# A gated cross-attention and node-graph kernel: scores as blocks of sixteen 32-row matmuls in four PSUM banks

## The chip, the cores and the metric

The kernel runs on one core of a Trainium2 chip (trn2). The metric is the device time of one execution in microseconds; the median of several executions is compared. Engines: PE is TensorE, DVE is VectorE, ACT is ScalarE, POOL is GpSimd, SP is SyncE, which issues the DMAs.

## What is computed

The input x is 32 sequences of 128 tokens with 256 features. A layernorm of x gives the queries of a cross attention over a second input (16 heads of 16 features, banded: a token sees only those within 64 places). Its output, times a gate, is added to x. A second layernorm of that goes through a graph of six attention nodes (8 heads of 32 features, no band), whose output is normalised and added with another gate. In short:

```
q = heads(LN(x) @ Wq.T + bq); k, v from ctx                 # 16 heads of 16
attn = softmax(where(|i-j| <= 64, q.k / 4, -inf))
x = x + tanh(g0) * (attn v @ Wo.T + bo)
nodes[-1] = LN(x)
for c in range(6):                                          # n = min(c+1, 5)
    q = ew[c,0] * (nodes[c-1] @ We[eq] + be[eq])
    k = ew[c,1] * (nodes[c-n] @ We[ek] + be[ek])
    v = ew[c,2] * (nodes[c-n + n//2] @ We[ev] + be[ev])
    o = mha(q @ Wq[c], k @ Wk[c], v @ Wv[c]) @ Wo[c]        # 8 heads of 32, softmax over 128 keys
    nodes[c] = act_w[c] * o + q
x = x + tanh(g1) * layernorm(nodes[5], ln_g, ln_b)
```

## The kernel before

**Work.** Four sequences are taken in one loop iteration, eight iterations in all. The four are two chains (z = 0 and 1) of two sequences each (256 tokens, TOK). An iteration has stage 0 (CROSS) and stages 1 to 6 (the nodes), then the output. The two chains are half a stage apart, so that one chain's matmuls run while the other waits for its softmax. Before the loop, weights of each edge are multiplied into those of its node (PE's products at L845 and L849), split into a high and a rest part (fp32r) and written to DRAM; in the loop SP reloads `w_in` and `w_out` for each stage.

**Steps.** A step is (kind, chain, stage, part). Each engine has a list of steps and works through it in order; semaphores join them. Every projection (`k`, `v`, `q`, `qh`, `keys`, `cross_out`, `node_out`) is a product of 256 x 256 weights in three passes (high x high, high x rest, rest x high), 12 matmuls of 256 columns by `project` (L822) or `project_rows` (L831); `node_out` has 24, for the edge and the mixed output together. The results go through two PSUM banks, `ps_proj`.

**Attention.** `k` and `quad` on DVE (L774, L784) write a block-diagonal K, `k_blk`: four heads beside one another, each head's rows kept and the others multiplied by zero. A unit is four heads of one sequence: `scores` is one 128x512 matmul over all 128 rows (L963) into one of two banks `ps_score`; in stage 0 a band matmul (L958) goes ahead of it and adds the mask. DVE takes the negative maximum of each head (L790), ACT the exponentials with their sums (L635), four instructions a unit; DVE the reciprocals (L796), POOL multiplies (L561, `scale`), PE transposes the four heads (L973, `turn_p`), DVE copies them to SBUF (L802), and `mix` multiplies with V (L997), 32 output columns a matmul, four matmuls a unit, into one of two banks `ps_out`. ACT and DVE evict it as high and rest parts `o_t` (L644, and L727, `out_rest`). A node stage has four units a chain, stage 0 eight.

**Order.** The tables `BEATS` and `LAG` give the order of each engine: PE's order is written by beats of a half-stage, and the others are shifted against it. In a beat of `node_node`, letters are S scores, D scale, T transposes, M mixing, R out_rest; a prime is the other chain's step.

```python
    "node_node": "S0 T3' k0 M2' v S1 D0 M3' R1' S2 node_out T0 D1 S3 k1 T1 D2 qh M0 T2 D3 R0 M1",
```

Scores of unit u wait for the exps of unit u - 2 (two banks). "Ahead" steps, the next iteration's layernorm, split, keys, q and v of chain 0, are issued at the end of an iteration.

## Time and profile before

| | |
|---|---|
| median of 3 runs | 2040.94 us (2037.89 to 2043.34) |
| profiled execution, span from first to last instruction | 2032.4 us |
| PE busy, of the span | 1907.5 us (94%) |
| DVE busy | 1365.2 us (67%) |
| ACT busy | 1139.7 us (56%) |
| POOL busy | 685.2 us (34%) |
| mean granted TensorE clock | 0.978 of 2.4 GHz |

The page gives the profiled execution by its span alone, 8.5 us under the median of the runs. Busy time is the time in which an engine has an instruction; PE's matmuls overlap, so the start of one to the start of the next is what it costs in the order. A matmul of fp32 data counts two records (x2 in a row is one matmul), and one of fp32r data, or a transpose, one. In the rows L12 is line 12 of the kernel, and a releaser behind the arrow is what ended an idle time.

### The profile page before, as it was taken

Reading aid. Unit: us, or ns where it says so; the run is one execution under the profiler, and the core shown is the slowest. Engines: PE = TensorE matmul, PEld = TensorE weight load, DVE = VectorE, ACT = ScalarE, POOL = GpSimd, SP = SyncE. Lnnn points to the kernel's source line nnn. Section 1 sums busy time; section 2 is a strip of 40 time slices with the busy share of each in tenths; the row PEclk is TensorE's granted clock in tenths of the full one; section 3 lists DMA queues with packets and bytes.
Section 4 is the critical chain, followed back from the end, with each engine's and each line's share of the span. In section 5 each row is a group of like instructions: output and inputs, shape, how many; then the busy total and the mean of one; then the engine's idle time right before and its main releaser. Section 6 shows DMA issues by size and latency. Waiting matters only on the chain.

```text
span 2032.4 us, 45433 instructions
## 1 busy us (share of the span) xinstructions
PE 1907.5 (94%) x14344; PEld 1412.0 (69%) x14344; DVE 1365.2 (67%) x2688; ACT 1139.7 (56%) x4989; POOL 685.2 (34%) x650
## 2 busy tenths in 40 slices
PE   7579999899989999899998999899998999989998
PEld 5556777667766777667776677667776677766776
DVE  2266667766677667776677666776667766677666
ACT  2245655556655565556655566565665566655655
POOL 0043223432254222532244322442225322353224
PEclk7789999999999999999999999999999999999999
DMA  7810213002220221201221022202212012210210
GB/s 253 312 67 32 105 66 118 28 35 102 104 99 8 84 105 68 91 32 70 88 105 54 32 105 105 95 12 84 85 72 106 23 63 105 105 44 33 104 74 12
DMA packets 38320, 166.91 MB, mean 82 GB/s; under 512 B 4528, under 2 KB 13616, under 8 KB 26288
## 3 DMA queue, kind: packets, MB, share of 16 engines
q1 hardware_dynamic: 38064, 163.64, 21.6%
q8 instruction: 144, 2.36, 0.5%
q14 instruction: 112, 0.92, 0.1%
HBM read 143.70 MB, written 19.92 MB: 81 GB/s over the span
## 4 chain that ended last, share of the span: by engine, by line
PE 67%; issue 16%; POOL 11%; DVE 2%; DMA 2%; ACT 1%; POOLq 0%; SPq 0%; DVEq 0%; ACTq 0%
PE ps_proj L822 26%; PE ps_score L963 17%; PE ps_turn L973 8%; POOL probs L561 8%; PE ps_proj L831 7%; PE ps_out L997 6%; PE ps_proj L849 2%; POOL rstd L538 1%; DMA k_blk<-wq_dram 1%; PE ps_score L845 1%; ACT probs L635 1%; DVE neg_max L790 1%; DMA k_blk<-wk_dram 1%; DVE normed_x L759 1%; PE ps_proj L903 1%
## 5 line engine op out<-in xcount | busy, mean ns | idle before, releaser
L635 ACT ACTIVATE probs<-ps_score,neg_max 128x128 f32<-128x128 f32 x2048 | 724.1, 374 | 445.5 <-DVE neg_max L790 442.2
L561 POOL TENSOR_TENSOR probs<-probs,inv_sum 128x512 f32<-128x512 f32 x512 | 545.5, 1066 | 1155.9 <-DVE inv_sum L796 1155.9
L963 PE MATMUL ps_score<-k_blk,qh_t 128*128 128x512 f32 x1024 | 555.9, 625 | 1.3 <-ACT probs L635 1.3
L790 DVE TENSOR_REDUCE neg_max<-ps_score 128x4 f32<-128x512 f32 x512 | 352.3, 688 | 184.2 <-PE ps_score L963 177.9
L802 DVE COPY probs_t<-ps_turn 128x512 f32<-128x512 f32 x512 | 348.8, 684 | 185.9 <-PE ps_turn L973 177.7
L635 ACT ACTIVATION_READ_ACCUMULATOR probs<-ps_score,neg_max 128x1 f32 x2048 | 434.5, 212 | 0.0
L822 PE MATMUL ps_proj<-node_t,w_in 128*128 128x256 f32 x2304 | 380.0, 308 | 0.0
L822 PEld LDWEIGHTS ps_proj<-node_t,w_in 128*128 128x128 f32 x2304 | 303.4, 191 | 56.3 <-issue 53.7
L973 PE MATMUL ps_turn<-ident,probs 128*128 128x128 f32 x2048 | 314.3, 277 | 29.4 <-POOL probs L561 27.5
L973 PEld LDWEIGHTS ps_turn<-ident,probs 128*128 128x128 f32 x2048 | 234.4, 141 | 130.8 <-issue 73.6
L774 DVE SCALAR_TENSOR_TENSOR k_blk<-ps_proj,b_node,own 128x1024 f32<-128x1024 f32 x192 | 243.5, 1268 | 8.6 <-PE ps_proj L822 8.6
L963 PEld LDWEIGHTS ps_score<-k_blk,qh_t 128*128 128x128 f32 x1024 | 166.5, 192 | 55.3 <-issue 49.4
L822 PE MATMUL ps_proj<-node_t,w_out 128*128 128x256 f32 x1152 | 199.7, 308 | 0.0
L644 ACT ACTIVATE o_t<-ps_out,b_node 128x256 fp32r<-128x256 f32 x192 | 91.2, 475 | 192.9 <-PE ps_out L997 192.7
L822 PEld LDWEIGHTS ps_proj<-node_t,w_out 128*128 128x128 f32 x1152 | 155.2, 188 | 36.0 <-issue 36.0
L822 PE MATMUL ps_proj<-o_t,w_out 128*128 128x256 f32 x1152 | 170.3, 283 | 1.7 <-DVE o_t L727 1.7
L997 PE MATMUL ps_out<-probs_t,v_row 128*32 128x128 f32 x3072 | 163.6, 287 | 0.0
L831 PE MATMUL ps_proj<-w_in,node_t 128*128 128x256 f32 x1152 | 160.1, 288 | 0.0
L822 PEld LDWEIGHTS ps_proj<-o_t,w_out 128*128 128x128 f32 x1152 | 150.9, 188 | 3.3 <-DVE o_t L727 3.3
L831 PEld LDWEIGHTS ps_proj<-w_in,node_t 128*128 128x128 f32 x1152 | 143.0, 188 | 12.7 <-issue 12.7
L997 PEld LDWEIGHTS ps_out<-probs_t,v_row 128*32 128x32 f32 x3072 | 61.5, 108 | 118.9 <-issue 94.6
L727 DVE SCALAR_TENSOR_TENSOR o_t<-ps_out,b_node,o_t 128x256 fp32r<-128x256 f32 x192 | 92.8, 483 | 66.7 <-ACT o_t L644 58.0
(83 smaller groups left out, 1525.7 us busy)
## 6 DMA issues: line engine op xcount, KB each, us to landing
w_in<-w_in_dram SPq DMA_DIRECT2D x46, 1536.0 KB, 6.3
w_out<-w_out_dram SPq DMA_DIRECT2D x46, 1024.0 KB, 9.4
w_in_dram<-node_t SPq DMA_DIRECT2D x12, 512.0 KB, 4.8
k_blk<-we_t_dram SPq DMA_DIRECT2D x18, 256.0 KB, 4.2
x_in<-x_dram SPq DMA_DIRECT2D x17, 256.0 KB, 2.7
ctx_t<-ctx_t_dram SPq DMA_DIRECT2D x17, 256.0 KB, 2.9
w_out_dram<-node_t SPq DMA_DIRECT2D x8, 512.0 KB, 6.0
out_dram<-result SPq DMA_DIRECT2D x16, 256.0 KB, 2.2
```

The costliest lines, as they stand in the source:

```text
L561: nc.gpsimd.tensor_tensor(p, p, bcast(inv_sum[:, u % 4, :], G, SEQ), ALU.mult).then_inc(sig("scaled", st), 1)
L635: last = nc.scalar.activation(probs[:, u % 3, j, :], ps_score[u % 2][:, j * SEQ:(j + 1) * SEQ], ACT.Exp, bias=neg_max[:, u % 4, j:j + 1], ...
L644: nc.scalar.activation(o_t[z][:, HIGH, half, :], ps_out[OUT_OF[st][0] % 2][:, 0:TOK], ACT.Identity, bias=bias[:, half:half + 1]).then_inc( ...
L727: nc.vector.scalar_tensor_tensor(out=o_t[z][:, REST, half, :], in0=ps_out[out_due(0, z, st.stage, half) % 2 ^ 1][:, 0:TOK], scalar=bias[:, ...
L774: nc.vector.scalar_tensor_tensor(out=k_blk[z][:, G * half:G * half + G, :], in0=keys, scalar=b_node[:, c, WK, half:half + 1], in1=bcast(ow ...
L790: nc.vector.tensor_reduce(neg_max[:, u % 4, :], ps_score[u % 2][:].rearrange("p (h k) -> p h k", h=G), AX_X, ALU.max, negate=True).then_in ...
L802: nc.vector.tensor_copy(probs_t[:, u % 2].rearrange("p h q -> p (h q)"), ps_turn[u % 2][:]).then_inc(sig("pt_ready", st), 1)
L822: last = nc.tensor.matmul(ps[:, col:col + TOK], w[:, i, k, half * P:(half + 1) * P], src[:, j, k, :], start=(start and n == 0), stop=(stop ...
L831: last = nc.tensor.matmul(ps[:, b * D:(b + 1) * D], src[:, i, k, b * SEQ:(b + 1) * SEQ], w[:, j, k, :], start=(n == 0), stop=(n == len(ter ...
L963: nc.tensor.matmul(ps_score[u % 2][:].rearrange("p (h k) -> p h k", h=G), qh_t[z][:, half, b * SEQ:(b + 1) * SEQ], k_blk[z][:, place:place ...
L973: last = nc.tensor.transpose(ps_turn[u % 2][:, j * P:(j + 1) * P], probs[:, u % 3, j, :], ident[:])
L997: last = nc.tensor.matmul(ps_out[n % 2][row:row + 32, b * SEQ:(b + 1) * SEQ], v, probs_t[:, u % 2, j, :], start=start, stop=stop)
```

## The change

Lines of the changed kernel are those of its own file.

**Scores.** `k_blk` and its DVE steps `quad` and the masking in `k` are gone. `k_t` keeps K once, in two copies by turns of stages (in stage 0: copy e has the rows of every second head, others zero, since heads are 16 rows there). One `scores` step now makes four units: sixteen matmuls over 32 rows each, 128 columns; the four strips j write to four banks `ps_score[j]`, the four places i in a bank are (half, sequence). A unit is now one bank: strip j, all four (half, sequence). The softmax step is a kind of its own, `soft` (X in the orders), one a bank. The next `scores` step waits for the exps of all four.

**Mixing.** One `mix` step a stage and chain (M), 16 matmuls (32 in stage 0), after all four (eight) transposed units are in SBUF (`probs_t` has room for them, per chain); one bank `ps_out`, which the next `mix` gets when `out_rest` of the one before is done. One bank `ps_turn` in place of two: four for scores, two for projections, one, one.

**Projections.** `k` is one step of two halves; `node_out` is split into `edge` (opens the bank) and `node_out` (adds the mixed part). `v_row` has two copies. `x_bias` is gone: the bias is added to `x_in` in place, so x is loaded after `cross_out`, not before.

**Orders.** `ORDERS` replaces the beats: one list of steps for each engine, written out. A token is kind, part, "/", chain, stage: S0/04 is scores of chain 0 in stage 4. In stage 0 the blocks of both chains alternate: S0/00, S0/10, S1/00, S1/10, where all units of chain 0 came first before.

```diff
-UNITS_OF = {s: 2 * N_HEADS // G for s in range(1, STAGES)} | {CROSS: 2 * A_HEADS // G}
...
+PROJ_BANKS, TURN_BANKS = 2, 1
...
-        k_blk = per_chain("k_blk", [P, 2 * G, TOK])
+        k_t = per_chain("k_t", [P, 2, KT, TOK])
...
-        ps_score = [bank(f"ps_score{i}") for i in range(2)]
-        ps_turn = [bank(f"ps_turn{i}") for i in range(2)]
-        ps_out = [bank(f"ps_out{i}") for i in range(2)]
+        ps_score = [bank(f"ps_score{i}") for i in range(G)]
+        ps_turn = [bank(f"ps_turn{i}") for i in range(TURN_BANKS)]
+        ps_out = bank("ps_out")
...
                 elif st.kind == "scores":
-                    u = number(st)
-                    b, half, place = unit_of(st)
-                    if u < 2:
-                        pe.wait_ge(of_body["exp_done"], it * TOTAL["exp_done", False])
-                    else:
-                        pe.wait_ge(*at("exp_done", it, of_unit("scores", u - 2)))
+                    u, e = UNITS.index((z, st.stage, G * st.part)), st.part if st.stage == CROSS else st.stage % 2
+                    if u:
+                        pe.wait_ge(*at("exp_done", it, of_unit("soft", u - 1)))
...
-                    nc.tensor.matmul(ps_score[u % 2][:].rearrange("p (h k) -> p h k", h=G),
-                                     qh_t[z][:, half, b * SEQ:(b + 1) * SEQ],
-                                     k_blk[z][:, place:place + G, b * SEQ:(b + 1) * SEQ],
-                                     start=(st.stage != CROSS), stop=True).then_inc(sig("scored", st), 1)
+                    for i in range(G):
+                        half, own_seq = i // PAIR, slice(i % PAIR * SEQ, (i % PAIR + 1) * SEQ)
+                        for j in range(G):
+                            rows_j = slice(32 * j, 32 * j + 32)
+                            last = nc.tensor.matmul(ps_score[j][:, i * SEQ:(i + 1) * SEQ], qh_t[z][rows_j, half, own_seq],
+                                                    k_t[z][rows_j, e, half, own_seq], start=(st.stage != CROSS), stop=True,
+                                                    skip_group_check=True)
+                    last.then_inc(sig("scored", st), 1)
...
                 elif st.kind == "mix":
+                    n = MIXES.index(st)
+                    if n:
+                        before = MIXES[n - 1]
+                        pe.wait_ge(*at("out_taken", it, Step("out_rest", before.z, before.stage, 0)))
...
+                    pe.wait_ge(*at("pt_ready", it, Step("turn_p", z, st.stage, units_of(st.stage) - 1)))
+
+                    for i in range(G):
+                        half, b = i // PAIR, i % PAIR
+                        for e in range(units_of(st.stage) // G):
+                            for j in range(G):
...
                 elif st.kind == "k":
-                    nc.vector.scalar_tensor_tensor(
-                        out=k_blk[z][:, G * half:G * half + G, :], in0=keys, scalar=b_node[:, c, WK, half:half + 1],
-                        in1=bcast(own[:, 8:12], G, TOK), op0=ALU.add, op1=ALU.mult).then_inc(sig("dve_took", st), 1)
+                    nc.vector.tensor_tensor(k_t[z][:, st.stage % 2], ps[:].rearrange("p (k t) -> p k t", k=KT),
+                                            bcast(b_node[:, c, WK], KT, TOK), ALU.add).then_inc(sig("dve_took", st), 1)
```

The regular period of the new orders (chain 0 in stage 4, chain 1 in stage 4, up to stage 5):

```
pe:  S0/04 edge/14 node_out/14 k/14 T0/04 qh/14 v/04 T1/04 S0/14 T2/04 v/14 T3/04 M/04 T0/14 edge/05 T1/14
     node_out/05 T2/14 k/05 T3/14 qh/05 M/14 S0/05
act: X0/04 node_out/14 X1/04 X2/04 qh/14 X3/04 v/04 X0/14 X1/14 v/14 M/04 X2/14 X3/14 node_out/05 qh/05 M/14
dve: X0/04 X1/04 D0/04 X2/04 node_out/14 k/14 D1/04 X3/04 T0/04 D2/04 T1/04 D3/04 X0/14 T2/04 X1/14 T3/04 D0/14
     X2/14 X3/14 D1/14 T0/14 R/04 D2/14 T1/14 D3/14 T2/14 node_out/05 k/05 T3/14 R/14 X0/05
```

And stage 0 on PE, up to the first scores of stage 1:

```
pe:  S0/00 turn/10 keys/10 q/10 T0/00 T1/00 S0/10 T2/00 v/10 T3/00 T0/10 T1/10 S1/00 T2/10 T3/10 T4/00 T5/00
     T6/00 S1/10 T7/00 M/00 T4/10 T5/10 cross_out/01 T6/10 T7/10 M/10 turn/01 cross_out/11 qh/01 k/01 v/01 S0/01
```

PE, a regular stage before, from the second scores of a unit's beat to the fourth: scores, transposes and mixing are single units between the projections.

```order
L963 MATMUL ps_score<-k_blk,qh_t 128x512
L969 REGISTER_ALU
L973 MATMUL ps_turn<-ident,probs 128x128 x4
L892 REGISTER_ALU
L822 MATMUL ps_proj<-node_t,w_in 128x256 x6
L997 MATMUL ps_out<-probs_t,v_row 32x128 x4
L868 REGISTER_ALU
L831 MATMUL ps_proj<-w_in,node_t 128x256 x12
```

PE, the same place of the changed kernel, from the scores of chain 1 in a regular stage to the mixing of chain 0.

```order
L927 MATMUL ps_score<-k_t,qh_t 128x128 x16
L933 REGISTER_ALU
L939 MATMUL ps_turn<-ident,probs 128x128 x4
L784 MATMUL ps_proj<-w_in,node_t 128x256 x12
L939 MATMUL ps_turn<-ident,probs 128x128 x4
L948 REGISTER_ALU
L959 MATMUL ps_out<-probs_t,v_row 32x128 x16
```

What moved: four score matmuls of 512 columns became sixteen of 128 in one place, and the four mixing groups of four matmuls one of sixteen behind the last transposes.

DVE before, a piece of a regular stage: one `out_rest` half (L727) between single maxima (L790).

```order
L774 SCALAR_TENSOR_TENSOR k_blk<-ps_proj,b_node,own 128x1024
L789 REGISTER_ALU
L790 TENSOR_REDUCE neg_max<-ps_score 128x4
L796 RECIPROCAL inv_sum<-row_sum 128x4
L725 REGISTER_ALU
L727 SCALAR_TENSOR_TENSOR o_t<-ps_out,b_node,o_t 128x256
```

DVE in the changed kernel, around `out_rest` of chain 1 and the first maxima of chain 0.

```order
L741 TENSOR_TENSOR k_t<-ps_proj,b_node 128x512
L754 COPY probs_t<-ps_turn 128x512
L686 REGISTER_ALU
L689 SCALAR_TENSOR_TENSOR o_t<-ps_out,b_node,o_t 128x256 x2
L745 REGISTER_ALU
L746 TENSOR_REDUCE neg_max<-ps_score 128x4 x2
```

What moved: both halves of `out_rest` stand together ahead of the first maximum of a new score block, and K is one addition of 512 columns in place of two masked broadcasts of 1024.

## Rows read from the trace of the kernel before

**Rows 1.** The page: busy us, share of the span, instructions.

```profile
span 2032.4 us, 45433 instructions
PE 1907.5 (94%) x14344; PEld 1412.0 (69%) x14344; DVE 1365.2 (67%) x2688; ACT 1139.7 (56%) x4989; POOL 685.2 (34%) x650
```

**Rows 2.** Windows of one iteration: cross, stages 1, 2, last.

```profile
core 0: us, PE busy (x) PEld busy (x) DVE busy (x) ACT busy (x) POOL busy (x), PEclk, DMA share, GB/s
598.30:646.70 48.40, 45.41 (x312) 30.67 (x310) 38.84 (x77) 29.66 (x142) 23.44 (x22) 1.00 0.09 29
646.70:680.10 33.40, 31.06 (x228) 21.94 (x225) 21.79 (x45) 16.77 (x75) 10.26 (x10) 0.95 0.13 48
680.10:709.10 29.00, 29.00 (x236) 22.06 (x232) 18.98 (x36) 18.24 (x79) 7.83 (x9) 1.00 0.24 92
...
796.20:837.00 40.80, 36.17 (x293) 27.53 (x290) 28.05 (x65) 21.15 (x86) 18.39 (x18) 0.98 0.26 99
```

**Rows 3.** Line L958: ns min/median/max, first and last start us.

```profile
L958 PE MATMUL ps_score<-band_r,ident_r x128: 392/496/1415, 117.7 to 1835.4; 128*128 128x512 f32 x128
```

**Rows 4.** The chain through one half-stage: start us, us, what.

```profile
1015.90 0.44 PE ps_turn L973 x4
1016.33 0.86 PE ps_score L963 x2
...
1018.34 1.43 PE ps_proj L822 x12
1019.77 0.36 PE ps_out L997 x8
1020.13 0.59 PE ps_turn L973 x4
...
1021.07 1.05 PE ps_score L963 x2
...
1027.53 2.87 PE ps_proj L822 x24
1030.40 0.44 PE ps_turn L973 x4
```

**Rows 5.** Timeline of PE in cross attention: start us, us.

```profile
626.08 1.07 PE L997 MATMUL ps_out<-probs_t,v_pad 128*32 128x128 f32 x16
627.08 0.50 PE L958 MATMUL ps_score<-band_r,ident_r 128*128 128x512 f32 x1
627.42 1.02 PE L963 MATMUL ps_score<-k_blk,qh_t 128*128 128x512 f32 x2
```

**Rows 6.** Timeline of the weight loads before the loop.

```profile
38.81 0.75 PEld L845 LDWEIGHTS ps_score<-be_col,k_blk 128*128 128x128 f32 x6
```

**Rows 7.** Timelines of ACT, DVE and POOL in regular stages.

```profile
1018.48 0.37 ACT L635 ACTIVATE probs<-ps_score,neg_max 128x128 f32<-128x128 f32 x1 [1.71 <-DVE neg_max L790]
1019.87 0.85 ACT L593 ACTIVATE qh_t<-ps_proj,b_node 128x256 f32<-128x256 f32 x2
...
1014.43 0.18 DVE L796 RECIPROCAL inv_sum<-row_sum 128x4 f32<-128x4 f32 x1 [0.68 <-ACT probs L635]
1014.69 1.04 POOL L561 TENSOR_TENSOR probs<-probs,inv_sum 128x512 f32<-128x512 f32 x1 [1.14 <-DVE inv_sum L796]
...
1016.37 0.69 DVE L802 COPY probs_t<-ps_turn 128x512 f32<-128x512 f32 x1 [1.76 <-PE ps_turn L973]
1016.98 0.87 DVE L718 SCALAR_TENSOR_TENSOR node_t<-ps_proj,b_node,node_t 128x256 fp32r<-128x256 f32 x2
1017.76 0.68 DVE L790 TENSOR_REDUCE neg_max<-ps_score 128x4 f32<-128x512 f32 x1
```

**Rows 8.** Groups of instructions: busy us, mean ns.

```profile
L774 DVE SCALAR_TENSOR_TENSOR k_blk<-ps_proj,b_node,own 128x1024 f32<-128x1024 f32 x192 | 243.5, 1268 | 8.6 <-PE ps_proj L822 8.6
L784 DVE TENSOR_TENSOR k_blk<-k_t,own 128x1024 f32<-128x1024 f32 x66 | 88.8, 1366 | 0.0
```

**Rows 9.** DMA issues: KB each, median us to landing.

```profile
x_in<-x_dram SPq DMA_DIRECT2D x17, 256.0 KB, 2.7
```

384 lines of the change are left out of this document (185 added, 199 removed).

## Prediction

> **What bounds the kernel now.** I read the busy shares first: PE 94%, DVE 67%, ACT 56%, POOL 34% [rows 1]. Then stretches of one loop iteration [rows 2]: 48.4 us of cross attention, 33.4 us of stage 1, four regular stages of 29.0 us each (the first stands there), and 40.8 us of the last stage with the next iteration's start. In a regular stage PE is busy for all 29.00 of 29.00 us at full clock, with ACT at 18 to 19 and DVE at 19 to 20. The first band matmul starts at 117.7 us [rows 3], so the loop takes 2032.4 - 117.7 = 1914.7 us, 239.3 an iteration. The chain that ended last is read over one half-stage (one chain's work, 1015.90 to 1030.40, 14.50 us) [rows 4]: all pieces are PE's and they abut. Scores are four pieces, 0.86 or 1.05 each (1.05 right behind a mixing group), 3.82 together; mixing is four of 0.36; transposes 0.44, or 0.59 behind a mixing group. So each step into and out of 32-column work costs the next group some 0.15 to 0.19. Only less PE time shortens the regular stages; and only until the waits between the engines, which PE now covers, come out.
>
> **The score block.** A unit is now one 128x512 matmul, two records of 0.43 us: three quarters of the block-diagonal K are zeros. After, sixteen matmuls (32 records) of 128 columns make four units, four at a time, one in each 32-row strip and its own bank. No row shows 32-row strips. The nearest are the mixing matmuls, 32 columns wide: eight records in 0.36 us, and sixteen records of two strips, eight rounds, in 626.08 to 627.08 = 1.00 us, 0.11 a round beyond start and end [rows 5]. A lone record streams 128 columns in a quarter of the 0.43 of 512, so 0.107: strips run side by side, and small weights load beneath. The weight loads of the new scores are larger: 128 columns. Loads behind 1-column matmuls show their price: six take 0.75 us with 0.19 for one, so (0.75 - 0.19) / 5 = 0.112 each [rows 6]. Bounds for the block:
> - all strips load and stream together: 8 rounds of 0.11 to 0.12 + 0.35 for start, end and the switch = 1.30 us;
> - a load is not hidden behind the stream of its own strip: 8 x 0.107 more = 2.16;
> - loads of all strips follow one another: 32 x 0.112 + 0.35 = 3.93.
> I take 1.30. The row nearest to it is the mixing group, where each strip runs on its own.
>
> The Trainium skill ("TensorE: Matmul & The Clock Gate", section on packing small matmuls) says that loads overlap running matmuls only where the row group differs, and gives 3.07 times for four 32-row strips at 512 columns. By it the four pieces' 3.44 would become 1.12, an estimate from that page, and with 0.35 for switches the block 1.47; the sum would be some 20 us longer in all. No run here shows that figure yet.
>
> **Mixing** becomes one block of 16 matmuls, 8 rounds: 1.00 + 0.13 for the group behind it = 1.13, in place of four times 0.36 plus four penalties of about 0.15, 2.0. In cross attention 32 matmuls, 16 rounds, 2.0 us.
>
> **PE per half-stage**: five products of 12 matmuls (1.43 each; 2.87 for the pair edge and node_out) 7.16 + transposes 4 x 0.44 = 1.76 + 1.30 + 1.13 = 11.35, against 14.50. If PE stayed the bound a stage would be 22.7. It does not stay so quite, because the new score block needs all four banks, so it waits until the last exp of the block before (of the other chain) is done, where now two banks alternate.
>
> **Timetable of a regular stage**, by the new order and durations of [rows 7]: max 0.69 (the next may start after 0.60), four exps 1.39 start to start and 1.50 to the end, reciprocal 0.18, normalising multiply on POOL 1.04, copy of probs 0.69, a projection's eviction in two halves 0.85 on ACT and 0.87 on DVE, each hop 0.03. A result is ready about 0.2 behind its group's end in the chain, since records outlast their slots (scores 1.02 in [rows 5], 0.86 in [rows 4]): a projection's 1.63 from its start, four transposes' 0.63. Times from the start of S0 of chain 0:
> - PE: S0 to 1.30; edge and node_out of chain 1 to 4.16, k to 5.59, T0 6.03; qh waits for DVE's node_out to 6.17, done 7.60; v 9.03, T1 9.47.
> - ACT: exps X0 from 2.40 (DVE's out_rest ran until 1.68); node_out 4.39; X1, X2 until 7.90, qh 8.65, X3 until 10.15.
> - PE: S0 of chain 1 at 10.18 (idle 0.71) to 11.48; T2, v, T3 to 13.79. With one transpose bank and the copy on DVE, the mixing block waits to 14.73 (idle 0.94), ends 15.86.
> - ACT: X0, X1 of chain 1 from 12.23, v, o_t at 15.87, X2, X3 until 19.50. PE: T0, edge, T1, node_out to 19.60, T2, k, T3 to 21.91, qh 23.34, mixing 24.47, and the next S0.
> So 24.5 us against 29.0: 22.7 of work and 1.8 idle. The banks of ps_proj hold: qh of chain 0 wants the bank that DVE leaves at 21.71.
>
> **Cross attention.** A block adds four band matmuls, 0.21 each (0.34 less the penalty, [rows 5]), ready at 2.15; with max 0.72 and four exps 5.67 a block takes 8.6 until the next may start. Three blocks are 25.7, and turn and q of the other chain, in ACT's queue between exps, add 1.3: the fourth block starts at 27.0. Behind it: transposes and copies, mixing of chain 0 at 30.4 to 32.1, its eviction behind the exps 33.4, out_rest 34.3, cross_out 36.0, and its sum on DVE 37.9, moments 39.2, POOL 40.0, normalize 40.8, turn 41.7 (behind mixing of chain 1), the two halves of it 43.6, and qh, k, v on PE: S0 of stage 1 at 48.2. This stretch gains nothing (48.4 now): score time taken from PE here was covered by exps all the same, and now blocks wait on ACT. What that work is worth comes out in **stage 1**, where the new order has only 17.3 us of PE work before S0 of stage 2: worked out the same way 21.3 against 33.4. Stage 2 takes one mixing block and one T more: 26.0. The **last stage**: S0 of chain 1 at 10.2, its last exp 19.1, mixing at 22.1, out_rest to 25.0, last_out 26.7, its eviction 27.5, turn and turn_back, DVE to 30.7, keys, q, v: 35.6 against 40.8.
>
> **Other parts.** DVE loses the K broadcasts, 243.5 + 88.8 us [rows 8], and gains 96 additions of 0.69 and 4 small ones a chain in cross attention: about 240 less. That is off the path now, and in the timetable DVE has gaps, so I price it at nothing beyond what the timetable holds. Exps on ACT stay 2048. SP: x is loaded after cross_out rather than after the bias was added; needed again only behind turn of stage 1, some 5 us later, against 2.7 us for a landing [rows 9]: nothing. The start of the program keeps its length.
>
> **Sum.** 48.2 + 21.3 + 26.0 + 3 x 24.5 + 35.6 = 204.6 an iteration, against 239.3: 34.7 x 8 = 278 less. I add 20 us for the clock: 0.95 over stage 1's 33.4 us [rows 2] is 3.4 us at 1.2 GHz, about one such spell an iteration, and PE is idle more in the cross stretch now, so I assume three, each costing 1.7 us of which half is on the path, 2.5 us x 8. Net 258. The span 2032.4 becomes 1774; the median of the runs is 8.5 above that span, so 1783 us.
>
> **Rivals.**
> 1. *Loads are serial.* The block costs 3.93, 2.63 more. Against the timetable: S0 of chain 0 shifts X3 and so the next block by 2.28 (0.35 are absorbed), and that block adds 2.63: 4.9 a stage, 29.4 us. Six stages 29.5, four cross blocks 10.5: 40 us x 8 = 320, so 2103 us, **slower**. For it: the 0.112 of [rows 6] for loads one behind another. Against: the mixing groups load four strips in the time of one round. It decides from a round of 0.39 us (a block of 3.4) on. The Trainium skill (the same page, section on LDWEIGHTS) says that a load takes as long for 32 rows as for 128, since the columns count; that much the 32 loads would cost if they cannot share, and this is the page's case against the change.
> 2. *A strip's load is not hidden.* Block 2.16: 0.51 + 0.86 a stage, 6 x 1.37 + 3.4 = 11.6 an iteration, 93 in all: 1876.
> 3. *The clock falls often*, since PE would have 32 us of work in the 48 of cross attention (45.4 busy in 48.4 now, [rows 2]): were 15 us of each iteration at 1.2 GHz, 7.5 us lost, less the 2.5 counted, it is 40 us more, 1823; were it 30 us, 100 more, 1883.
> 4. *Nothing comes of it*, 2041 us: the four-bank wait costs all that PE saves. It would have to cost 4.5 us more a stage than the 1.8 of the timetable; ACT, the slowest after PE, has only 18 us of work a stage [rows 2], so I see no place for it.
>
> **How the numbers follow.** Forecast (1740 to 1830) 0.58; rival 2 0.15; rival 3 0.08; rival 1 0.12; rival 4 or within 0.3% 0.02; faster than 1740 (cross blocks overlapping better than I have them) 0.05. The range from 1740 to 1890 leaves out rival 1 and the ends. Faster 0.86, same 0.02, slower 0.12; 0.3% is about what a measurement tells from no change.
>
> **What would show it.** Right: sixteen score matmuls starting four by four, 0.11 to 0.12 us between rounds; regular stages of 24 to 25 us with PE idle before S0 and before mixing, waiting for exps and for the copy; cross stretch near 48. Wrong: loads 0.1 us apart within a round; stages near 29; PE's granted clock far below 0.95; ACT waiting for scores for longer than 2 us at each block.

## The result, and the profile after

| | before | changed |
|---|---|---|
| median of the runs beside one another | 2042.14 us (4 runs, 2037.89 to 2044.29) | 1870.82 us (4 runs, 1868.62 to 1876.81) |
| span of the profiled execution | 2032.4 us | 1866.8 us |
| mean granted TensorE clock | 0.978 | 0.934 |

The ratio is 0.9158, with a 95% interval of 0.9133 to 0.9182: 171 us faster. The forecast was 1783 us, so the direction held and the time lies inside the range of 1740 to 1890, but 88 us of the gain did not come: the time is outside the 1740 to 1830 that stood for the forecast itself, in the part of the range that rivals 2 and 3 had.

The page of the changed kernel, its first rows and its row of the granted clock (each digit a fortieth of the span, in tenths of full speed), for comparison with [rows 1]:

```profile
span 1866.8 us, 49471 instructions
PE 1561.1 (84%) x17416; PEld 1393.9 (75%) x17416; DVE 1139.0 (61%) x2594; ACT 1092.7 (59%) x4955; POOL 670.7 (36%) x650
PEclk8778999899998999899997999979998899989999
```

PE lost 346 us of busy time and is no longer the engine that is always busy: 84% in place of 94%. DVE lost 226 us. The clock's row has an 8 or a 7 every few slices.

The windows of one iteration, cut as in [rows 2] at the first scores of a stage: cross, stage 1, stage 2, a regular stage, the last stretch.

```profile
core 0: us, PE busy (x) PEld busy (x) DVE busy (x) ACT busy (x) POOL busy (x), PEclk, DMA share, GB/s
777.40:832.20 54.80, 40.11 (x437) 33.17 (x436) 34.21 (x85) 27.64 (x140) 21.05 (x21) 0.88 0.05 16
832.20:853.70 21.50, 18.22 (x217) 16.32 (x216) 14.70 (x33) 16.15 (x75) 8.74 (x9) 1.00 0.21 75
853.70:879.40 25.70, 24.37 (x316) 22.45 (x316) 16.55 (x36) 17.07 (x78) 11.57 (x11) 1.00 0.27 104
...
903.60:928.10 24.50, 22.76 (x280) 21.24 (x280) 15.68 (x34) 17.37 (x78) 8.32 (x8) 1.00 0.28 109
...
951.90:993.30 41.40, 32.31 (x335) 29.17 (x335) 25.35 (x63) 20.17 (x85) 16.85 (x16) 0.96 0.31 111
```

The three rows in the middle fit the forecast (21.3, 26.0, 24.5). The first and the last don't. The medians over the eight iterations (the last stretch of the eighth goes to the end of the program), all from the start of the first score record of a stage to the next, and the forecast by the same mark (a cross stretch loses the 1 us of its band matmuls to the stretch before it):

| | forecast | measured | difference |
|---|---|---|---|
| cross | 47.2 | 56.8 | +9.6 |
| stage 1 | 21.3 | 21.4 | +0.1 |
| stage 2 | 26.0 | 25.8 | -0.2 |
| stages 3 to 5 | 24.5 each | 24.2, 24.5, 23.8 | -1.0 |
| last stretch | 36.6 | 41.8 | +5.2 |
| iteration | 204.6 | 218.3 | +13.7 |

The timeline of PE over a regular stage (start us, us, what, and the idle time before with its releaser), which answers to [rows 4]:

```profile
686.32 1.17 PE L927 MATMUL ps_score<-k_t,qh_t 32*128 32x128 f32 x32
687.42 1.69 PE L774 MATMUL ps_proj<-node_t,w_out 128*128 128x256 f32 x12
...
696.65 1.17 PE L927 MATMUL ps_score<-k_t,qh_t 32*128 32x128 f32 x32 [0.73 <-ACT probs L596]
697.75 0.66 PE L939 MATMUL ps_turn<-ident,probs 128*128 128x128 f32 x4
...
701.10 1.08 PE L959 MATMUL ps_out<-probs_t,v_row 128*32 128x128 f32 x32 [0.88 <-DVE probs_t L754]
702.21 0.66 PE L939 MATMUL ps_turn<-ident,probs 128*128 128x128 f32 x4
...
709.73 1.08 PE L959 MATMUL ps_out<-probs_t,v_row 128*32 128x128 f32 x32
710.88 1.17 PE L927 MATMUL ps_score<-k_t,qh_t 32*128 32x128 f32 x32
```

Read against the timetable, from 686.32: scores of chain 1 at 10.33 (forecast 10.18) after 0.73 idle (0.71), mixing of chain 0 at 14.78 (14.73) after 0.88 idle (0.94), the next stage at 24.56 (24.47). The score block takes 687.42 - 686.32 = 1.10 us, less than the 1.30 that I had priced (read record by record, its eight rounds start 0.11 us apart as priced; start, end and switch take 0.2 and not 0.35), and the two waits stand where the timetable put them, released by an exponential and by the copy of probs.

The same timeline over a cross stretch:

```profile
771.66 1.58 PE L784 MATMUL ps_proj<-w_cross,ctx_s 128*128 128x256 f32 x12
776.28 1.19 PE L917 MATMUL ps_score<-band_r,ident_r 128*128 128x512 f32 x4 [3.04 <-issue]
777.41 0.49 PE L927 MATMUL ps_score<-k_t,qh_t 32*128 32x128 f32 x5
778.94 2.08 PE L927 MATMUL ps_score<-k_t,qh_t 32*128 32x128 f32 x27 [1.04 <-issue]
...
789.23 1.19 PE L917 MATMUL ps_score<-band_r,ident_r 128*128 128x512 f32 x4 [0.75 <-ACT probs L596]
790.34 1.17 PE L927 MATMUL ps_score<-k_t,qh_t 32*128 32x128 f32 x32
...
798.05 1.19 PE L917 MATMUL ps_score<-band_r,ident_r 128*128 128x512 f32 x4 [0.57 <-ACT probs L596]
799.18 1.17 PE L927 MATMUL ps_score<-k_t,qh_t 32*128 32x128 f32 x32
800.28 0.66 PE L939 MATMUL ps_turn<-ident,probs 128*128 128x128 f32 x4
801.85 0.63 PE L939 MATMUL ps_turn<-ident,probs 128*128 128x128 f32 x4 [0.92 <-DVE probs_t L754]
804.03 0.66 PE L939 MATMUL ps_turn<-ident,probs 128*128 128x128 f32 x4 [1.55 <-POOL probs L524]
805.57 1.06 PE L939 MATMUL ps_turn<-ident,probs 128*128 128x128 f32 x4 [0.89 <-DVE probs_t L754]
807.51 1.09 PE L939 MATMUL ps_turn<-ident,probs 128*128 128x128 f32 x4 [0.88 <-DVE probs_t L754]
808.25 2.06 PE L917 MATMUL ps_score<-band_r,ident_r 128*128 128x512 f32 x4
810.24 2.09 PE L927 MATMUL ps_score<-k_t,qh_t 32*128 32x128 f32 x32
```

Three things are to be seen that the forecast did not have.
- **The loop's boundary.** Before 776.28 PE sits idle for 3.04 us for "issue", that is, for nothing that the profile shows, and then once more for 1.04 us in the middle of the first score block. The end of the loop body lies at the first of them. By the table's mark the 3.04 belong to the last stretch and the 1.04 to cross attention.
- **The clock.** From 805.57 to 812 every group takes nearly twice its time: transposes 1.06 in place of 0.63, band and scores 812.26 - 808.25 = 4.01 in place of 800.28 - 798.05 = 2.23. So do the 27 score records from 778.94 on (2.08) and the projection behind them (2.91 against 1.66 at 791.86): the clock is at 1.2 GHz from 778.3 to 785.1 and from 805.6 to 812.4. The window's granted clock is 0.88. Ahead of the second fall PE has had, since 800.28, only groups of four transposes with 0.9 to 1.6 us of idle time between them.
- **The queue.** The fourth block (808.25) has no idle time before it: it is not an exponential that it waits for but T6 of chain 0, which stands ahead of it in PE's list and waits for DVE's copy.

From one block's first band matmul to the next, medians over eight iterations: 13.3, 8.8 and 12.1 us, and 24.0 from the fourth to the scores of stage 1. The timetable had 9.9 (the 8.6 of a block and the 1.3 of the other chain's work), 8.6, 8.6 and 21.2. So the block itself was forecast well (8.8 against 8.6, where nothing of the three falls), and the stretch is off by 3.4, 0.2, 3.5 and 2.8.

The DVE group that stands in place of the first of [rows 8], and that of cross attention:

```profile
L741 DVE TENSOR_TENSOR k_t<-ps_proj,b_node 128x512 f32<-128x512 f32 x96 | 65.8, 685 | 4.2 <-PE ps_proj L774 4.2
L735 DVE TENSOR_SCALAR k_t<-ps_proj,b_cross,own 128x256 f32<-128x256 f32 x68 | 32.2, 537 | 17.3 <-PE ps_proj L774 17.0
```

### The profile page after: what moved, and what is told of

The parts are those of the page before. It is cut to its first block, busy times and chain, and to the rows that moved or that the text cites. A ratio compares the mean times of both kernels' runs of the same rounds, so it can differ in the third digit from the quotient of the medians.

```text
span 1866.8 us, 49471 instructions
## 1 busy us (share of the span) xinstructions
PE 1561.1 (84%) x17416; PEld 1393.9 (75%) x17416; DVE 1139.0 (61%) x2594; ACT 1092.7 (59%) x4955; POOL 670.7 (36%) x650
## 4 chain that ended last, share of the span: by engine, by line
issue 47%; POOL 25%; PE 20%; DVE 3%; ACT 3%; DMA 2%; POOLq 1%; SPq 0%; ACTq 0%; DVEq 0%
POOL probs L524 21%; PE ps_proj L774 7%; PE ps_turn L939 4%; PE ps_proj L802 2%; PE ps_score L927 2%; PE ps_out L959 2%; PE ps_proj L784 1%; DMA probs_t<-wq_dram 1%; POOL rstd L501 1%; ACT probs L596 1%; POOL x L509 1%; PE ps_score L798 1%; POOL ctx_s L497 1%; DVE probs_t L754 1%; POOLq L522 1%
## 5 line engine op out<-in xcount | busy, mean ns | idle before, releaser
L596 ACT ACTIVATION_READ_ACCUMULATOR probs<-ps_score,neg_max 128x1 f32 x2048 | 479.0, 234 | 0.0
L939 PE MATMUL ps_turn<-ident,probs 128*128 128x128 f32 x2048 | 333.3, 287 | 92.8 <-POOL probs L524 49.6
L774 PE MATMUL ps_proj<-node_t,w_in 128*128 128x256 f32 x2304 | 310.0, 284 | 17.8 <-DVE node_t L673 11.3
L774 PEld LDWEIGHTS ps_proj<-node_t,w_in 128*128 128x128 f32 x2304 | 281.3, 188 | 29.5 <-DVE node_t L680 16.2
L556 ACT ACTIVATE qh_t<-ps_proj,b_node 128x256 f32<-128x256 f32 x224 | 95.7, 488 | 174.9 <-PE ps_proj L774 174.9
L927 PE MATMUL ps_score<-k_t,qh_t 32*128 32x128 f32 x4096 | 174.1, 308 | 28.3 <-ACT qh_t L556 9.7
L927 PEld LDWEIGHTS ps_score<-k_t,qh_t 32*128 32x128 f32 x4096 | 146.7, 208 | 67.9 <-issue 58.2
L751 DVE RECIPROCAL inv_sum<-row_sum 128x4 f32<-128x4 f32 x512 | 90.1, 176 | 133.2 <-ACT probs L596 128.1
L774 PE MATMUL ps_proj<-o_t,w_out 128*128 128x256 f32 x1152 | 155.6, 284 | 15.0 <-DVE o_t L689 15.0
L774 PE MATMUL ps_proj<-node_t,w_out 128*128 128x256 f32 x1152 | 160.1, 287 | 0.0
L774 PEld LDWEIGHTS ps_proj<-o_t,w_out 128*128 128x128 f32 x1152 | 140.6, 188 | 18.0 <-DVE o_t L689 17.1
L774 PEld LDWEIGHTS ps_proj<-node_t,w_out 128*128 128x128 f32 x1152 | 141.6, 188 | 7.0 <-issue 1.6
L959 PE MATMUL ps_out<-probs_t,v_row 128*32 128x128 f32 x3072 | 103.8, 275 | 16.2 <-DVE probs_t L754 14.0
```

The costliest lines, as they stand in the source:

```text
L556: last = nc.scalar.activation(out[:, h, :], ps[:, h * TOK:(h + 1) * TOK], ACT.Identity, bias=bias[:, h:h + 1])
L596: last = nc.scalar.activation(probs[:, u % 3, i, :], ps_score[j][:, i * SEQ:(i + 1) * SEQ], ACT.Exp, bias=neg_max[:, u % 4, i:i + 1], accu ...
L751: nc.vector.reciprocal(inv_sum[:, u % 4, :], row_sum[:, u % 4, :]).then_inc(sig("inv_ready", st), 1)
L774: last = nc.tensor.matmul(ps[:, col:col + TOK], w[:, i, k, half * P:(half + 1) * P], src[:, j, k, :], start=(start and n == 0), stop=(stop ...
L927: last = nc.tensor.matmul(ps_score[j][:, i * SEQ:(i + 1) * SEQ], qh_t[z][rows_j, half, own_seq], k_t[z][rows_j, e, half, own_seq], start=( ...
L939: last = nc.tensor.transpose(ps_turn[u % TURN_BANKS][:, i * P:(i + 1) * P], probs[:, u % 3, i, :], ident[:])
```

## The experiments

Each kernel is the changed one with the edit shown, but for two that start from the kernel before, as said there. Ratios are against the kernel before on the same chip, with the 95% interval. That kernel's median was between 2042 and 2046 us on the chips used, so a difference of 4 us between two changed kernels says nothing. "At 1.2 GHz" is time at the lower of the clock's two levels, by the granted clock.

### One strip after the other

```diff
-                    for i in range(G):
-                        half, own_seq = i // PAIR, slice(i % PAIR * SEQ, (i % PAIR + 1) * SEQ)
-                        for j in range(G):
+                    for j in range(G):
+                        for i in range(G):
+                            half, own_seq = i // PAIR, slice(i % PAIR * SEQ, (i % PAIR + 1) * SEQ)
```

> The changed kernel with the two loops of the score block swapped: all four matmuls of a 32-row strip, then those of the next strip. The same matmuls, banks and waits. Theory 1 (the gain is PE's score time, and it comes from four strips running side by side): consecutive matmuls now share a strip, so 32 records follow one another at 0.112 us, a block takes about 3.8 us instead of 1.10, 2.7 more; by the timetable 5.0 a regular stage (29.6 us) and 41 an iteration, about 2200 us, slower than the kernel before. Theory 2 (the gain comes from DVE's relief and the new order, score time being covered): not above 1900. Between the two if loads or streams of one strip overlap partly.

Measured: 2161.78 us (before 2046.49; ratio 1.0562, 1.0520 to 1.0605). PE's timeline of this kernel:

```profile
760.55 2.81 PE L927 MATMUL ps_score<-k_t,qh_t 32*128 32x128 f32 x32
763.29 1.69 PE L774 MATMUL ps_proj<-node_t,w_out 128*128 128x256 f32 x12
...
788.06 2.81 PE L927 MATMUL ps_score<-k_t,qh_t 32*128 32x128 f32 x32
```

The block takes 763.29 - 760.55 = 2.74 us in place of 1.10, and the stage 788.06 - 760.55 = 27.5 in place of 24.56. The timetable's slope was that each stage pays twice the block's growth, less 0.35: 2 x 1.64 - 0.35 = 2.93, and 2.95 was measured. So the gain of the change hangs on the order of two loops: the same sixteen matmuls, strip after strip, leave the kernel 5.6% slower than before. The Trainium skill ("TensorE: Matmul & The Clock Gate", the section on packing small matmuls) says that weight loads slip under a running matmul only where the row group is another one. The block's time agrees in direction (1.10 us against 2.74), but the single records of this trace don't: in both orders the records of one strip start 0.107 to 0.112 us apart, the time of one load in [rows 6], where a load and a stream of 0.107 behind one another would take 0.22. So a strip's loads are hidden behind its own matmuls too. What the order decides is how many strips run side by side. Alternating, all four do, their records 7 to 12 ns apart within a round. Strip after strip, a strip's first record starts beside the fifth of the eight of the strip before, 0.55 us after that one's start: 3 x 0.55 and eight rounds of 0.11 for the last strip make 2.5 of the 2.74.

The stages explain only part of the loss. Cross attention is 71.3 us in place of 56.8, of which the four blocks are 4 x 1.64 = 6.6, and PE is at 1.2 GHz for 57 us an iteration, where the changed kernel has 24.

### The kernel before, with a light K

The kernel before, with the K eviction of L774 writing the keys of one head of the four. It leaves out the keys of the other three.

> The kernel before with its masked eviction of K on DVE in the node stages writing one head instead of four (256 columns instead of 1024, some 0.8 us less, 192 times); it leaves out the keys of three heads of four, the scores are still multiplied in full. Theory 1 (PE bounds the kernel before, DVE's relief alone is worth nothing): within 6 us of the kernel before, 2041. Theory 2 (DVE is a bound of its own in both kernels): up to 0.8 x 4 a stage less, 1900 to 2000.

Measured: 2040.94 us (before 2043.20; ratio 0.9991, 0.9966 to 1.0017). Its page:

```profile
span 2051.9 us, 45433 instructions
...
PE 1923.4 (94%) x14344; PEld 1421.7 (69%) x14344; DVE 1221.7 (60%) x2688; ACT 1140.1 (56%) x4989; POOL 685.7 (33%) x650
```

DVE's busy time falls by 143 us and the kernel's time by nothing that is clear of the interval: with PE at 94%, this work of DVE was covered.

### DVE's work put back

The addition that evicts K is done four times in place of once (each repeat waits for the one before).

```diff
-                    nc.vector.tensor_tensor(k_t[z][:, st.stage % 2], ps[:].rearrange("p (k t) -> p k t", k=KT),
-                                            bcast(b_node[:, c, WK], KT, TOK), ALU.add).then_inc(sig("dve_took", st), 1)
+                    ks = [s for s in ORDER["dve"] if s.kind == "k"]
+                    for n in range(4):
+                        if n:
+                            dve.wait_ge(k_again, it * (3 * len(ks)) + (3 * ks.index(st) + n))
+                        nc.vector.tensor_tensor(k_t[z][:, st.stage % 2], ps[:].rearrange("p (k t) -> p k t", k=KT),
+                                                bcast(b_node[:, c, WK], KT, TOK), ALU.add)\
+                            .then_inc(sig("dve_took", st) if n == 3 else k_again, 1)
```

> The changed kernel with the addition that evicts K in the node stages made four times over, one behind the other, 2.1 us more of DVE 96 times, a little more than the masked broadcasts took (two of 1.17 against 0.60 us). Theory 1 (the prediction's, DVE is off the path, its relief worth nothing): within 10 us of 1871. Theory 2 (by the timetable: the third max and the reciprocals stand behind K's eviction, so the exps and the last copy of probs come later now that PE no longer covers them): about 1.0 us at the second score block and 1.0 at the mixing of each stage, 2.0 x 48, about 1970 us.

Measured: 2044.67 us (before 2046.49; ratio 0.9985, 0.9958 to 1.0011). The whole gain is gone, though PE's work is that of the changed kernel and DVE's total, 1330.7 us, is still below that of the kernel before. First DVE's timeline, then PE's:

```profile
713.65 2.87 DVE L746 TENSOR_TENSOR k_t<-ps_proj,b_node 128x512 f32<-128x512 f32 x4
716.43 0.68 DVE L760 COPY probs_t<-ps_turn 128x512 f32<-128x512 f32 x1
...
725.45 2.86 DVE L746 TENSOR_TENSOR k_t<-ps_proj,b_node 128x512 f32<-128x512 f32 x4
```

```profile
713.81 1.66 PE L780 MATMUL ps_proj<-node_t,w_in 128*128 128x256 f32 x12
717.26 1.08 PE L965 MATMUL ps_out<-probs_t,v_row 128*32 128x128 f32 x32 [1.79 <-DVE probs_t L760]
...
728.36 1.68 PE L790 MATMUL ps_proj<-w_in,node_t 128*128 128x256 f32 x12 [2.15 <-DVE k_t L746]
```

Both chains pay. Once the copy of the last transposes stands in DVE's queue behind K, and mixing waits 1.79 us for it; once PE wants the projection bank that K's eviction holds, and waits 2.15. 96 evictions, each 2.1 us longer, cost 2044.67 - 1870.82 = 174 us, 1.81 each. This puts back a little more than was taken away: 2.87 us a K here against two broadcasts of 1.27 in [rows 8], 2.54.

### One addition more

The same edit with two additions in place of four.

> The changed kernel with the addition that evicts K made twice instead of four times, 0.7 us more of DVE 96 times (2.1 us, four times over, cost 174 us: 1.81 us each of the 96, so some 0.3 us of slack each, or a slope below one). Theory 1 (DVE has a fixed slack of about 0.3 us at each K, behind that all counts): 0.4 x 96 = 38, about 1909. Theory 2 (no slack, the cost is proportional): 0.7 x 0.86 x 96 = 58, about 1929. Theory 3 (the slack is as large as the timetable has it, 1.2 us ahead of the third max's use and 0.4 ahead of the mixing): 15 us, 1886.

Measured: 1902.61 us (ratio 0.9295, 0.9255 to 0.9335), 32 us more than the changed kernel for 96 x 0.69 = 66 us of work, 0.33 us each. The next 1.4 us of each cost (2044.67 - 1902.61) / 96 = 1.48. So DVE has about 0.35 us to spare at each K, and beyond it everything counts. By that slope the 0.33 us a K that the run before put back too much cost 96 x 0.33 x 1.48 / 1.38 = 34 us, an estimate: with K at its old length the changed kernel would be at about 2010. Together with the two runs before: the relief of DVE alone is worth nothing, all the rest of the change with K at its old length some 30 us by this estimate, and both together 171.

### The order of the blocks in cross attention

The lists of PE, DVE, ACT and POOL are relabelled so that both blocks of chain 0 come first. PE's:

```diff
-        S0/00 turn/10 keys/10 q/10 T0/00 T1/00 S0/10 T2/00 v/10 T3/00 T0/10 T1/10 S1/00 T2/10 T3/10 T4/00 T5/00
-        T6/00 S1/10 T7/00 M/00 T4/10 T5/10 cross_out/01 T6/10 T7/10 M/10 turn/01 cross_out/11 qh/01 k/01 v/01 S0/01
+        S0/00 turn/10 keys/10 q/10 T0/00 T1/00 S1/00 T2/00 v/10 T3/00 T4/00 T5/00 S0/10 T6/00 T7/00 T0/10 T1/10
+        T2/10 S1/10 T3/10 M/00 T4/10 T5/10 cross_out/01 T6/10 T7/10 M/10 turn/01 cross_out/11 qh/01 k/01 v/01 S0/01
```

> The changed kernel with the blocks of stage 0 in the old sequence: both blocks of chain 0, then both of chain 1, by exchanging the names of the second and third block and their units in all orders; everything else stands where it stood. Theory 1 (the alternation is worth nothing by itself, since each block waits for the four exps of the one before, whichever chain it is): within 8 us of 1871. Theory 2: with chain 0 first its second block needs no q and k of chain 1, and the start of the stage is up to 1 us shorter, 8 us in all; or, with the mixing of both chains behind the last block all the same, chain 1 comes later by up to 3 us, 24 us more.

Measured: 1877.90 us (ratio 0.9204, 0.9177 to 0.9231). The iteration, summed from the medians of its stretches, is 218.2 us against 218.3 (cross attention 57.5 against 56.8, the last stretch 40.9 against 41.8). The profiled execution is 9.7 us longer; 3.5 of that lie ahead of the loop, where the code is the same (the first scores begin at 128.6 us against 125.1), and the other 6 are less than 1 us an iteration. The alternation of the chains is worth no more than that.

### T6 behind the fourth block

```diff
-        T6/00 S1/10 T7/00 M/00 T4/10 T5/10 cross_out/01 T6/10 T7/10 M/10 turn/01 cross_out/11 qh/01 k/01 v/01 S0/01
+        S1/10 T6/00 T7/00 M/00 T4/10 T5/10 cross_out/01 T6/10 T7/10 M/10 turn/01 cross_out/11 qh/01 k/01 v/01 S0/01
```

> The changed kernel with T6 of chain 0 in stage 0 behind the fourth score block (S1 of chain 1) instead of ahead of it, on PE alone. Theory 1: the fourth block stands in PE's queue behind a transpose that waits for POOL and for the copy of the one before, 1.3 us beyond the last exp; the move gives that back, eight times, about 1860 us. Theory 2: the block starts sooner but the transposes behind it are what the mixing waits for, so nothing is gained: 1871.

Measured: 1887.01 us (ratio 0.9241, 0.9212 to 0.9270), 16 us slower, and I had expected a gain. The fourth block does come sooner (10.4 us behind the third in place of 12.1), but from it to stage 1 it is 26.6 us in place of 24.0: the transposes that moved back are those that mixing of chain 0 waits for, and all behind it. By the mean of the eight iterations cross attention is 1.3 us longer (57.7 against 56.4), 10 of the 16 us; the rest lies in the last stretch and in a later start. The queue's wait can't be had back by that exchange.

### Matmuls that compute nothing, to hold the clock

Four band matmuls into `ps_out`, whose result nobody reads, before each group of transposes of cross attention but the last four.

```diff
+                    if st.stage == CROSS and (z == 0 or st.part < 4):
+                        for _ in range(4):
+                            nc.tensor.matmul(ps_out[:], ident_r[:], band_r[:].rearrange("p h k -> p (h k)"),
+                                             start=True, stop=True)
```

> The changed kernel with four more matmuls (128 x 512, the band, into the mixing bank that is free then) ahead of each transpose group of stage 0, twelve groups an iteration; they compute nothing that is used. Theory 1 (what the cross and last stretches take beyond the forecast, some 9 and 6 us an iteration, is in large part PE at 1.2 GHz, some 20 of 56 us of the cross stretch): with PE busy the clock stays at 2.4 GHz in the cross stretch, which falls from 56.5 to about 52, and the time to about 1835 us. Theory 2 (the waits between the engines were counted too low and the clock costs little): the fillers only add, 0.86 us at up to twelve places, and the time is 1871 or more.

Measured: 1861.45 us (ratio 0.9114, 0.9087 to 0.9142), 9 us faster. Time at 1.2 GHz in cross attention fell from 18.6 us an iteration to 5.2. But some 1.2 us of filling ahead of every group also delays transposes that the next copy, maximum and exponential wait for: from the second block to the third it is now 9.8 us in place of 8.8. And the last stretch, where nothing was filled, grew by 1.5 us an iteration, with 9.7 us at 1.2 GHz in place of 5.4; why is not shown. So the next kernel fills only where PE was idle, with three matmuls before seven of the groups:

```diff
+FILLED = ((0, 0), (0, 1), (0, 3), (1, 0), (1, 1), (0, 4), (0, 5))
...
+                    if st.stage == CROSS and (z, st.part) in FILLED:
+                        for _ in range(3):
+                            nc.tensor.matmul(ps_out[:], ident_r[:], band_r[:].rearrange("p h k -> p (h k)"),
+                                             start=True, stop=True)
```

> The changed kernel with three matmuls of filling ahead of seven transpose groups of stage 0, none ahead of the two groups behind each score block (where the twelve fillings of four delayed DVE's maxima by about 1.1 us a block). Theory 1: the clock is held nearly as well and the delays are gone: the cross stretch at 51 to 53 us, about 1845. Theory 2: what the fillings gave and what they cost cannot be parted, and the time is that of the twelve, about 1861, or above.

Measured: 1843.82 us (ratio 0.9029, 0.9005 to 0.9052), 27 us faster than the changed kernel. PE's timeline from the third block on, and the window of the stretch:

```profile
798.65 0.63 PE L944 MATMUL ps_turn<-ident,probs 128*128 128x128 f32 x4 [0.91 <-DVE probs_t L755]
799.03 0.94 PE L936 MATMUL ps_out<-band_r,ident_r 128*128 128x512 f32 x3
800.83 0.66 PE L944 MATMUL ps_turn<-ident,probs 128*128 128x128 f32 x4 [0.85 <-POOL probs L525]
801.24 0.94 PE L936 MATMUL ps_out<-band_r,ident_r 128*128 128x512 f32 x3
802.37 0.63 PE L944 MATMUL ps_turn<-ident,probs 128*128 128x128 f32 x4 [0.19 <-DVE probs_t L755]
803.88 0.63 PE L944 MATMUL ps_turn<-ident,probs 128*128 128x128 f32 x4 [0.87 <-DVE probs_t L755]
804.26 1.17 PE L918 MATMUL ps_score<-band_r,ident_r 128*128 128x512 f32 x4
805.36 1.17 PE L928 MATMUL ps_score<-k_t,qh_t 32*128 32x128 f32 x32
```

```profile
774.40:826.60 52.20, 41.73 (x462) 33.94 (x461) 34.29 (x85) 27.64 (x140) 21.03 (x21) 0.95 0.06 17
```

The fillings lie in what was idle time, the transposes behind them keep their 0.63 us, and the fourth block runs at the full clock: band and scores 2.2 us. The third block's distance to the fourth falls from 12.1 to 9.4 us and the way to stage 1 from 24.0 to 22.3. That is 4.4 us an iteration, 35 in all, on two terms that the forecast had too small; the last stretch takes some of it back (7.3 us at 1.2 GHz in place of 5.4). PE does more work here and the kernel is faster.

### Two iterations in one pass of the loop

```diff
-            with pe.Fori(0, ITERS) as it:
-                for st in ORDER["pe"]:
-                    step(it + 1 if st in AHEAD else it, st)
+            with pe.Fori(0, ITERS // 2) as pair:
+                for n in range(2):
+                    for st in ORDER["pe"]:
+                        step(pair * 2 + (n + 1) if st in AHEAD else pair * 2 + n, st)
```

and the same for ACT, DVE and POOL. No instruction of the computation changes, and half of the boundaries go.

> The changed kernel with two iterations written out in each pass of the loop of PE, ACT, DVE and POOL, so four passes instead of eight; the work and its order are the same. Theory 1: at each loop boundary PE issues nothing for 3.1 us and comes back at 1.2 GHz, which the timetable had left out; three or four boundaries fewer give back 3.1 us each and some 2 us of the slower first block, 15 to 20 us in all, about 1853. Theory 2: the boundary hides behind waits of the other engines, and the code that is twice as long costs as much in instruction loads: 1871 or more.

Measured: 1849.23 us (ratio 0.9063, 0.9041 to 0.9085), 21.6 us faster. From the first to the second block it is now 10.0 to 10.4 us in the five iterations that begin no later pass, and 13.1 to 13.6 in the three behind a boundary. The timetable had 9.9. The same edit on the kernel before tells whether this is the change's doing:

> The kernel before with two iterations in each pass of the loop of PE, ACT, DVE and POOL. Theory 1 (PE's idle time at the boundary, 3.25 us there, is a cost of the loop in both kernels, so the forecast's last stretch left out what the trace of before held already): 4 x 3.3 = 13 us less, about 2028. Theory 2 (the longer code costs it back): 2041 or more.

Measured: 2032.09 us (before 2044.86; ratio 0.9934, 0.9910 to 0.9958), 12.8 us faster. So the boundary is no cost that the change brought; it was in the kernel before too, as a row of its list of waits says (line waited for: us in total, times, longest):

```profile
PE ps_score L958 <- issue: 21.1, 7, 3.4
```

Seven passes behind the first, 3 us each, and my timetable for the stretches around it left them out. It is worth more in the changed kernel, 21.6 us. There each boundary that goes also gives back 3.2 us of the distance from the first block to the second, in which PE stood idle once more and ran at 1.2 GHz (15.0 us an iteration of cross attention at that level in place of 18.6). What of this is idle time and what is clock, the run doesn't part.

### Both, and fillings in the last stretch too

The fillings of seven places and the two iterations a pass in one kernel:

> The changed kernel with two iterations a loop pass and the seven fillings of three matmuls in stage 0 together. Theory 1 (boundary and clock are separate costs; alone they gave 21.6 and 27 us): their sum less what both counted, the 1.2 GHz of the first block, 1871 - 21.6 - 27 + 0 to 8 = 1822 to 1830. Theory 2 (both repair the same slow first block): about 1840.

Measured: 1812.88 us (before 2044.86; ratio 0.8871, 0.8847 to 0.8894), 58 us faster than the changed kernel, against 27 + 21.6 = 48.6 for the two alone. Half of the surplus is the start of the program: from the first scores to the end the profiled executions take 1741.7 us (changed), 1717.2 (two a pass), 1712.4 (fillings) and 1683.1 (both), so 24.5 + 29.3 = 53.8 against 58.6. To that, fillings ahead of the next iteration's turn, keys and v in the last stretch:

```diff
+TAIL_FILLED = {"turn": 3, "keys": 7, "v": 2}
...
+                if st in AHEAD:
+                    for _ in range(TAIL_FILLED.get(st.kind, 0)):
+                        nc.tensor.matmul(ps_out[:], ident_r[:], band_r[:].rearrange("p h k -> p (h k)"),
+                                         start=True, stop=True)
```

> The kernel with two iterations a pass and seven fillings, and fillings also in the last stretch, where PE waits for ACT and DVE around the next iteration's turn, keys and v of chain 0: three, seven and two matmuls into the mixing bank. Theory 1: the half clock of the last stretch (5 to 7 us an iteration) goes too, and keys, q and v run at 1.43 instead of up to 2.7: 1.5 us an iteration, 10 us less than without, about 1815. Theory 2: these matmuls stand in front of work that is ready, and nothing or a loss of 5 us comes out.

Measured: 1797.53 us (5 runs, 1793.15 to 1801.15; ratio 0.8793, 0.8769 to 0.8817), the fastest of all, and 73 us below the changed kernel. Its clock's row and its windows of cross attention and of the last stretch:

```profile
PEclk8879999999999999999999999999999999999999
```

```profile
752.80:802.30 49.50, 39.25 (x462) 31.55 (x461) 35.36 (x87) 27.64 (x140) 21.75 (x22) 1.00 0.07 22
921.90:962.10 40.20, 33.38 (x344) 29.36 (x344) 25.32 (x63) 20.20 (x85) 16.91 (x16) 1.00 0.33 115
```

Cross attention is 49.5 us at the full clock, in place of 54.8 at 0.88, with less PE busy time than the changed kernel had although its 21 fillings run in it too: the lower clock had stretched the others. The iteration is 208.1 us, 3.5 above the forecast's 204.6.

## Why the prediction was right, and where it was off

**What bounds the kernel: right.** PE's time was the price of a regular stage, and the stage fell from 29.0 to 24.5 us as PE's work fell. The timetable of [rows 7]'s durations gave each wait of the regular stage within 0.15 us.

**The score block: right, mis-sized a little.** "all strips load and stream together" holds: 1.10 us against 1.30. The term that was mis-sized is the 0.35 for start, end and switch, which is 0.2. The upper bounds, 2.16 and 3.93 (rivals 2 and 1), are refuted, and so is the estimate of 1.47 beside them: 3.44 us of four pieces became 1.10, 3.1 times less. Rival 2's 1876 us is nearer to the measured time than the forecast, but by luck, since a strip's load is hidden in either order of the loops. A block of 2.74 us, where neighbours share a strip, makes the kernel slower than before, as rival 1 had said of slow loads, but the loads aren't what is slow: too few strips run side by side.

**DVE's relief, "off the path now", priced "at nothing beyond what the timetable holds": a reason that misleads.** The number was right, because the timetable used the light eviction. But the sentence reads as if the relief could be done without. It can't: it was worth nothing only as long as PE covered it (2 us in the kernel before, inside the interval), and with PE's cut in place 2.1 us more at each K cost 174 us. I should have priced the change without that part too.

**Cross attention, forecast 48.2 (47.2 by the other mark): the step that failed.** Its blocks were right (8.8 against 8.6), and it is 9.6 us an iteration longer than the timetable, mostly by three terms, of which the first two lie in the last stretch's 5.2 as well.
- The loop's boundary: 3.04 us without issue and 1.04 more in the first block. Shown by taking half the boundaries away: -21.6 us, part of it clock, and the first block at the forecast's distance where no boundary is. In the kernel before it was in the row of the last stretch [rows 2], 40.8 us, and the waits of PE named it; I replaced that row by a timetable of work, and so dropped it.
- The clock: "so I assume three" spells, "2.5 us x 8". The mean granted clock says (1 - 0.934) x 2 = 13% of the span at 1.2 GHz, 246 us, against 4.4% and 89 us before; 24 us of each iteration, 18.6 in cross attention and 5.4 in the last stretch; the rest lies ahead of the loop. I had assumed about 10. The fillings show what it costs: 27 us in cross attention, and 15 in the last stretch. So rival 3's mechanism was real, at 24 us between its cases of 15 and 30 us an iteration. Its price was half the time spent at the lower clock. The fillings took 10.4 and then 5.1 us of that time from each iteration, 124 us in all, and brought back 42: a third of it, where the rival has half and my own term a quarter. My reading is that the rest hides behind exponentials, or goes into the fillings' own time; no run parts the two. By the rival's price 24 us would have given about 1859, close to the measured time by luck, since it stands in for the boundary and the queue too.
- T6 of chain 0 ahead of the fourth block: that block waits behind a group of transposes and not for an exponential. With the clock held at full it is 9.4 us from block to block in place of the forecast's 8.6, 0.8 x 8 = 6 us. Only read off the timelines; the one exchange tried made it worse, so whether another order avoids it is open.

**The sum.** From the first band matmul to the end the changed kernel takes 1743.5 us, 107 more than eight times the timetable, of which 20 were allowed for the clock. Add a start that was 5.6 us later than in the profile before (first band matmul 123.3 us against 117.7 in [rows 3]), and take off 4.5, since the median lies 4.0 us above the profiled span and not 8.5: that makes the 88. The later start isn't the change's: in the experiments, whose code ahead of the loop is the changed kernel's, the first scores begin anywhere between 119.4 and 131.9 us. The boundary and the fillings in both places give 73 us back. The loop of that fastest kernel is still 34 us above the timetable: some 12 are the three boundaries left, and each iteration has 0.8 at the fourth block, 1.0 from there to stage 1 (22.2 us against 21.2), 1.7 in a last stretch without a boundary (38.3 against 36.6) and 0.4 in the first blocks, less the 1.0 of the regular stages. What the 1.0 and the 1.7 are, no run shows.

**What would have shown it wrong.** Of my own signs, two did appear, both in cross attention: "PE's granted clock far below 0.95" (0.88 there, if 0.934 over the span), and "ACT waiting for scores for longer than 2 us at each block":

```profile
801.14 0.37 ACT L596 ACTIVATE probs<-ps_score,neg_max 128x128 f32<-128x128 f32 x1 [3.15 <-DVE neg_max L746]
```

The second was no good sign there, for the timetable itself has 8.6 us from block to block and 5.67 of exponentials, 2.9 between them; in the regular stage the same idle time is 1.5 to 1.7. And the sign of being right that names a cross stretch near 48 failed. Rival 4, that the four-bank wait costs all that PE saves, is refuted: that wait is 0.73 us a stage.

## What to carry to other kernels

Where PE is the bound and its work is cut, cut with it what the other engines do in the same stage, and price each alone and both together: here the one was worth nothing, the other some 30 us by an estimate, and the pair 171. A timetable built from durations of work forecasts a steady stage to a tenth of a microsecond, but stretches around a loop's end and stretches in which PE falls idle need two more rows from the trace, the time without issue and the granted clock. Small matmuls of 32 rows are to be issued so that neighbours lie in different strips, for then four run side by side; the loop order alone decided between 8% faster and 6% slower.

## What was not expected of the hardware

- Matmuls whose result nobody reads made the kernel faster: 27 us with 21 of them an iteration, laid into PE's idle time, by holding the clock at 2.4 GHz where PE would otherwise have 40.1 busy us of 54.8. In the kernel before, with 45.4 of 48.4 [rows 2], the clock in this stretch was 1.00 without them.
- A pass of the loop costs PE 2.5 to 3.8 us without issue, in every kernel here. The changed kernel has 0.7 to 1.5 us more a few matmuls later; the kernel before has none there, nor has the last kernel, with fillings in both places. Two iterations a pass are worth 12.8 us in the kernel before and 21.6 in the changed one.
- Sixteen matmuls of one strip after the other take 2.74 us, and yet no load is waited for: within a strip the records follow one another every 0.11 us, as in the fast order. What is lost is the strips' running side by side, all but three of eight rounds at each border.
- The start of the program, with the same code, ends anywhere between 119.4 and 131.9 us from kernel to kernel. Differences of a few microseconds between two kernels are to be read from the first scores on.
